# First layer and gate/up of a conditional residual network in one program, with two of the four token chunks one row tile behind

## What was changed

There is one program. Every buffer has a fixed place, and the buffers of gate/up share the places of the first layer. Banks are shared in the same way, and the wait for all stores between the two programs is gone.

- TensorE takes the pairs of row tile and chunk in the order of ORDER: chunks 0 and 1 of a row tile, then chunks 2 and 3 of the row tile before. Four pairs stand behind the last chunk 1.
- All four chunks of x are split by TensorE (transposes, then a subtraction with a negated identity) and ScalarE; for chunks 2 and 3 it was GpSimd that subtracted.
- The x operands of the first half are made by four VectorE operations on 128x2048 (x_sum) out of blocks loaded from XR_d into the place of x of chunks 0 and 1, and the last blocks come straight from the banks. XS_d is no longer written and read for this half.
- The first weights of gate/up are loaded and transposed, and their first parts split, ahead of the end of the first layer.

```diff
-                    for u in range(XFIRST, NX):
-                        gp.wait_ge(s_hiX, u + 1)
-                        gp.wait_ge(s_raw, u - XFIRST + 1)
-                        nc.gpsimd.tensor_tensor(xl[:, u // KD, u % KD, :], x1n_st[:, u % 2, :],
-                                                xh[:, u // KD, u % KD, :].bitcast(f32), ALU.subtract).then_inc(s_loP, 1)
...
-                    def pair_sums(k):
-
-                        r11, r12, r21, r22 = xsb[k % 2]
-                        dve.wait_ge(s_xsl[k % 2], 64 * (k // 2 + 1))
-                        dv.tensor_tensor(r11, r12, r11, ALU.subtract).then_inc(s_xs, 1)
-                        dv.tensor_tensor(r12, r22, r12, ALU.subtract).then_inc(s_xs, 1)
-                        dve.wait_ge(s_xs, 4 * k + 1)
-                        dv.tensor_tensor(r22, r22, r11, ALU.subtract).then_inc(s_xs, 1)
-                        dve.wait_ge(s_xs, 4 * k + 3)
-                        dv.tensor_tensor(r21, r21, r22, ALU.subtract).then_inc(s_xs, 1)
...
-                                if first and XFIRST + KD * c + k < NX:
-                                    x_group(XFIRST + KD * c + k)
-
-                            if c == 1 and left >= 2:
-                                lb_group(o + 2)
-                            if c == 2:
-                                if left >= 1:
-                                    w_groups(o + 1)
-                                if left >= 2:
...
+        ORDER = [(0, 0), (0, 1)]
+        for o in range(1, KD - 1):
+            ORDER += [(o, 0), (o, 1), (o - 1, 2), (o - 1, 3)]
+        ORDER += [(KD - 1, 0), (KD - 1, 1), (KD - 2, 2), (KD - 1, 2), (KD - 2, 3), (KD - 1, 3)]
+        TURN = {oc: i for i, oc in enumerate(ORDER)}
...
+        xh = place("xh1", [P, 7, KH, CH], f32r, XBYTES)
+        xl = place("xl1", [P, 7, KH, CH], f32r, 0)
+        xr = place("xr1", [P, 7, KH, CH], f32, 0)
...
+                sp.wait_ge(s_gat1, 3 * NB * 16)
+                load_bn(0)
+                load_adapters(KD - 1)
+                store_x1(LAST0)
+                stored(sp, TURN[KD - 2, 1] + 1)
+                load_raw(0, 0, KH, 0, s_x[0])
+                load_raw(1, 0, KH, 3, s_x[3])
+                load_raw(0, KH, KD - 1, 2, s_x[2])
+                store_x1(LAST1)
+                load_raw(1, KH, KD - 1, 6, s_x[6])
+                load_wn(1)
+                store_adapters(KD - 1)
+                store_x1(TURN[KD - 2, 2])
...
+                def nat_lo(u, end):
+                    if u + 1 < end:
+                        nat_hi(u + 1)
+                    act.wait_ge(s_neg, u + 1)
+                    nc.scalar.copy(lxl[u // KD][:, u % KD, :], bankN[u % 2]).then_inc(s_loX, 1)
...
+                out_x1(LAST1)
+                adapters_hi(KD - 1)
+                b_hi(0)
+                hi(2)
+                out_x1(TURN[KD - 2, 2])
+                x_hi(0, 0)
+                hi(3)
+                out_x1(TURN[KD - 1, 2])
+                x_hi(0, 1)
+                out_x1(TURN[KD - 2, 3])
+                x_hi(0, 2)
+                out_x1(TURN[KD - 1, 3])
+                x_hi(0, 3)
...
+                def x_sum(n):
+                    r = [xr[:, s, :, :] for s in range(7)]
+                    out_, a, b = ((T1, T3, R11), (T3, R22, T3), (T2, R22, T1), (T4, R21, T2))[n]
+                    if n == 0:
+                        dve.wait_ge(s_main, LAST1 + 1)
+                        dve.wait_ge(s_x[0], 16)
+                        dve.wait_ge(s_x[3], 16)
+                    if n == 1:
+                        dve.wait_ge(s_x[6], 16)
+                        dve.wait_ge(s_last, 2)
+                    if n == 3:
+                        dve.wait_ge(s_x[2], 16)
+                        dve.wait_ge(s_xsum, 3)
+                    elif n > 0:
+                        dve.wait_ge(s_xsum, 1)
+                    dv.tensor_tensor(r[out_], r[a], r[b], ALU.subtract).then_inc(s_xsum, 1)
...
+                adapters_lo(KD - 1)
+                b_lo(0)
+                lo(2)
+                x_sum(0)
+                x_lo(0, 0)
+                for n in range(1, 4):
+                    x_sum(n)
+                x_lo(0, 1)
...
+                def nat_step(u, end):
+                    c, k = u // KD, u % KD
+                    if u + 1 < end:
+                        nat_group(u + 1)
+                    if u in (1, XFIRST + 1):
+                        pe.wait_ge(s_lblo, 1 + u // XFIRST)
+                    if u >= 2:
+                        pe.wait_ge(s_loX, u - 1)
+                    for tt in range(TT):
+                        te.matmul(bankN[u % 2][:, tt * P:(tt + 1) * P], nat_tile(u, tt), ident[:, :],
+                                  is_transpose=True, start=tt == 0, stop=False)
+                    pe.wait_ge(s_hiX, u + 1)
+                    te.matmul(bankN[u % 2], minus[:, :], lxh[c][:, k, :], start=False, stop=True).then_inc(s_neg, 1)
...
+                        if o == 0 and c < 2:
+                            nat_step(XFIRST + KD * c + k, NX)
...
+                for o in range(KD - 1):
+                    main(TURN[o, 0])
+                    main(TURN[o, 1])
+                    if o == 0:
+                        pe.wait_ge(s_loX, NX)
+                    if o + 2 < KD:
+                        lb_group(o + 2)
+                    if o > 0:
+                        main(TURN[o - 1, 2])
+                    w_groups(o + 1)
+                    if o + 2 < KD:
+                        lora_delta(o + 2)
+                    adapters_tr(o)
+                    if o > 0:
+                        main(TURN[o - 1, 3])
+                main(LAST0)
+                main(LAST1)
+                adapters_tr(KD - 1)
+                for i in range(LAST1 + 1, NORD):
+                    main(i)
```

More of the change, by code:

```diff
@@ L90, in cond_resid_kernel @@
     XR_d = dram("XR_d", [NC, KD, P, CH], f32)
-    XS_d = dram("XS_d", [NC // 2, 4, KD // 2, P, CH], f32)
+    XS_d = dram("XS_d", [4, KD // 2, P, CH], f32)
     LT_d = dram("LT_d", [7, NC // 2, NJ, P, CH], f32)
@@ L113, in cond_resid_kernel @@
         half_of = keep("half_of", [P, CB], f32)
[L115 to L129, removed]
         s_x1tst = [sem(f"s_x1tst{i}", ctx) for i in range(2)]
@@ L767, in cond_resid_kernel, with place @@
-        shared.close()
+        st = ctx
+        XBYTES = 7 * KD // 2 * CH * 4
+        CBYTES = 2 * KD * CH * 4
+        base = -(-nc.sbuf_base // 32) * 32
+        keep("place", [P, (4 * CBYTES + 81408 + base - nc.sbuf_base) // 4], f32)
+        def place(name, shape, dt, at):
+            return nc.alloc_sbuf_tensor_at(name, shape, dt, offset=base + at)
+        S0 = 4 * CBYTES
+        lxh = [place(f"lxh{c}", [P, KD, CH], f32r, c * CBYTES) for c in range(NC)]
+        lxl = [place(f"lxl{c}", [P, KD, CH], f32r, c * CBYTES + CBYTES // 2) for c in range(NC)]
@@ new lines, in cond_resid_kernel @@
+        qa, qb, qc, nrm = (place(name, [P, D], f32, S0 + 4 * D * n)[:, :] for n, name in enumerate(("qa", "qb", "qc", "nrm")))
+        qsum = place("qsum", [P, D], f32, S0 + 16384)
+        eff = place("eff", [P, D], f32, S0 + 20480)
+        lw = place("lw", [P, D], f32, S0 + 24576)
+        la = place("la", [P, D], f32r, S0 + 28672)
+        xnat = place("xnat", [P, 2, TT, CH], f32, S0 + 32768)
+        W_AT = (52736, 60928, 40960)
+        lwh = [place(f"lwh{i}", [P, KD, P], f32r, S0 + W_AT[i]) for i in range(3)]
@@ new lines, in cond_resid_kernel @@
+        lwl = [place(f"lwl{i}", [P, KD, P], f32r, S0 + W_AT[i] + 4096) for i in range(3)]
+        x1t_st = place("x1t_st", [P, 2, CH], f32, S0 + 69120)
+        at_st = place("at_st", [P, NC, P], f32r, S0 + 73216)
+        bd_hi = place("bd_hi", [P, P], f32, S0 + 75264)
+        bd_lo = place("bd_lo", [P, P], f32, S0 + 75776)
+        abn = place("abn", [P, 3, P], f32, S0 + 76288)
+        ident = place("ident", [P, P], f32, S0 + 77824)
+        lb = place("lb", [P, 2, RL], f32, S0 + 78336)
+        minus = place("minus", [P, P], f32r, S0 + 78848)
@@ new lines, in cond_resid_kernel @@
+        lbT = place("lbT", [P, 2, P], f32r, S0 + 79360)
+        scale = place("scale", [P, KD, GR], f32, S0 + 80384)
+        rscale = place("rscale", [P, KD, GR], f32, S0 + 80640)
+        cb = place("cb", [P, LEVELS], f32, S0 + 80896)
+        cbt = place("cbt", [P, LEVELS], f32, S0 + 80928)
+        thr = place("thr", [P, LEVELS], f32, S0 + 80960)
+        step = place("step", [P, LEVELS], f32, S0 + 80992)
+        msk = place("msk", [P, 4 * CB], f32, S0 + 81024)
+        idx = place("idx", [1, NB], i32, S0 + 81056)
@@ new lines, in pb, with pb2 @@
+        def pb(name):
+            return st.enter_context(nc.psum_tensor(name, [P, CH], f32))
+        def pb2(name):
+            return st.enter_context(nc.psum_tensor(name, [P, 2, CH], f32))
+        bank1 = pb("bank1")
+        bankA = pb2("bankA")
+        bank7 = pb("bank7")
+        bank5 = pb("bank5")
+        bankC = pb2("bankC")
+        bankT = pb("bankT")
```

(203 more changed lines are left out.)

2657 lines of the change are left out of this document (1181 added, 1476 removed).

## What the kernel has to compute

```python
# x: (8, 256, 1024); first layer: weight (1024, 1024), lora rank 64
lora_delta = lora_B @ lora_A * (LORA_ALPHA / LORA_RANK)
wg = (weight + lora_delta).reshape(O, I // GROUP, GROUP)
normalized = wg / scale
idx = jnp.searchsorted(thresholds, normalized, side='left')     # 7 thresholds
w = (cb[idx] - normalized) + normalized
w_eff = (w * scale).reshape(O, I) + lora_delta
x = x + x @ w_eff.T
# second layer: F = 2752, all weights (F, 1024) or (1024, F)
gate = x @ W_gate.T + adapter(x, A_gate, B_gate)
up = x @ W_up.T + adapter(x, A_up, B_up)
act = silu(gate) * up
out = x + act @ W_down.T + adapter(act, A_down, B_down)
```

## The kernel as it stood

| what | value |
|---|---|
| median of three runs | 1760.45 us |
| profiled execution, its own time | 1760.91 us |
| its span | 1759.3 us |
| TensorE busy | 1623.1 us (92%) |
| VectorE busy | 1293.0 us (73%) |
| ScalarE busy | 553.8 us (31%) |
| GpSimd busy | 552.2 us (31%) |
| last matmul of the first layer starts | 257.51 us |
| first matmul of gate/up starts | 300.12 us |

### Profiler output for the unedited kernel

How to read it: one execution, slowest core, us unless ns; L and a number is a source line. 1 busy time by engine, 2 the same in 40 slices (tenths; PEclk the granted TensorE clock), 3 DMA queues, 4 the chain that set the end, 5 groups by cost and what they waited for, 6 DMA issues and landing times.

```text
span 1759.3 us, 21579 instructions
## 1 busy us (share of the span) xinstructions
PE 1623.1 (92%) x7120; PEld 1320.2 (75%) x7120; DVE 1293.0 (73%) x1756; ACT 553.8 (31%) x981; POOL 552.2 (31%) x415
## 2 busy tenths in 40 slices
PE   6799981699999999996889999999999899999999
PEld 5578860478888888874778888888767688888887
DVE  6999943778888888979678888887765665674342
ACT  5411110433333333334133333333331332332231
POOL 3930001135665555652145555544310000000000
PEclk9999995799999999998899999999999999999999
DMA  6573247536666777766357877754358876565463
GB/s 213 136 140 100 85 163 219 156 87 164 165 171 149 173 173 175 176 187 206 77 126 178 184 180 175 174 145 106 98 161 195 204 188 161 143 188 173 151 186 106
DMA packets 389278, 278.85 MB, mean 159 GB/s; under 512 B 229168, under 2 KB 303920, under 8 KB 389040
## 3 DMA queue, kind: packets, MB, share of 16 engines
q1 hardware_dynamic: 308144, 246.36, 53.2%
q10 hardware_dynamic: 78944, 25.32, 6.1%
q0 software_dynamic: 2080, 5.80, 1.8%
HBM read 177.28 MB, written 94.34 MB: 154 GB/s over the span
## 4 chain that ended last, share of the span: by engine, by line
PE 71%; DVE 4%; ACTq 2%; DMA 2%; SPq 2%; issue 1%; ACT 1%; DVEq 0%
PE bank L1746 19%; PE bankA L1746 13%; PE bankC L1746 12%; PE bank L1854 8%; PE bankA L1854 5%; PE bankC L1854 5%; PE bankT L1854 3%; ACTq L1387 2%; PE bankT L1790 1%; PE bankT L1791 1%; PE bankC L1759 1%; PE bankC L1772 1%; DMA ll<-LT_d 1%; SPq L1006 1%; DMA xl<-XS_d 1%
## 5 line engine op out<-in xcount | busy, mean ns | idle before, releaser
L1344 ACT CAST rh<-wt 128x512 fp32r<-128x512 f32 (+1 forms) x308 | 188.0, 611 | 511.2 <-PE bankA L1759 116.6
L1492 DVE TENSOR_TENSOR rl<-wt,rh 128x512 fp32r<-128x512 f32 (+1 forms) x308 | 265.6, 868 | 9.1 <-ACT rh L1344 9.1
L1746 PE MATMUL bank<-xh,rh 128*128 128x512 f32 (+1 forms) x528 | 208.9, 396 | 42.2 <-DVE xl L1499 42.2
L1592 DVE TENSOR_TENSOR ll<-ll,lh 128x512 fp32r<-128x512 f32 (+1 forms) x154 | 106.9, 696 | 173.4 <-ACT lh L1399 173.2
L1746 PE MATMUL bank<-xl,rh 128*128 128x512 f32 (+1 forms) x528 | 208.7, 395 | 0.0
L1746 PE MATMUL bank<-xh,rl 128*128 128x512 f32 (+1 forms) x528 | 208.6, 395 | 0.0
L1399 ACT CAST lh<-ll 128x512 fp32r<-128x512 f32 (+1 forms) x154 | 95.0, 620 | 306.2 <-DMA ll<-LT_d 216.1
L1746 PEld LDWEIGHTS bank<-xh,rh 128*128 128x128 f32 (+1 forms) x528 | 99.8, 189 | 65.1 <-issue 42.6
L1746 PE MATMUL bankA<-xh,rh 128*128 128x512 f32 (+1 forms) x352 | 138.2, 393 | 5.5 <-DVE xl L1499 5.5
L1746 PE MATMUL bankC<-xl,rh 128*128 128x512 f32 (+1 forms) x352 | 138.1, 392 | 0.0
L1746 PE MATMUL bankC<-xh,rh 128*128 128x512 f32 (+1 forms) x352 | 138.0, 392 | 0.0
(11 more groups left out here) (205 smaller groups left out, 3673.8 us busy)
## 6 DMA issues: line engine op xcount, KB each, us to landing
ll<-LT_d SPq DMA_DIRECT2D x140, 256.0 KB, 2.9
wn<-in_L_cond_W_gate_dram SPq DMA_DIRECT2D x80, 256.0 KB, 5.3
wn<-in_L_cond_W_up_dram SPq DMA_DIRECT2D x80, 256.0 KB, 5.1
RT_d<-dt SPq DMA_DIRECT2D x70, 256.0 KB, 3.2
ql<-RT_d SPq DMA_DIRECT2D x70, 256.0 KB, 3.7
LT_d<-ev ACTq DMA_DIRECT2D x60, 256.0 KB, 2.6
dn<-in_L_cond_W_down_dram SPq DMA_DIRECT2D x86, 128.0 KB, 3.8
LT_d<-s2a SPq DMA_DIRECT2D x40, 256.0 KB, 4.1
```

What stands on the lines that cost most here:

```text
L1344: nc.scalar.copy(rh[:, v % RING, 0:KH * rows], wsrc(RSRC[p], rows)).then_inc(s_hi, 1)
L1492: dv.tensor_tensor(rl[:, v % RING, 0:KH * rows], wsrc(RSRC[p], rows), rh[:, v % RING, 0:KH * rows].bitcast(f32), ALU.subtract).then_inc(s_ ...
L1592: dv.tensor_tensor(ll[0:rows, n % NL, :], ll[0:rows, n % NL, :].bitcast(f32), lh[0:rows, n % NL, :].bitcast(f32), ALU.subtract).then_inc(s ...
L1746: last = te.matmul(OUT[p][0:rows, :], a[:, u % RING, cols], b[:, OPND[p], k, :], start=first and k == ks[0] and n == 0, stop=k == KH - 1 a ...
```

## Measured

Faster: a run takes 2.6% less time than it did.

The changed kernel takes 1714.43 us (median of four runs, 1712.69 to 1715.04) against 1759.97 us; the ratio is 0.9735, with a 95% interval of 0.9717 to 0.9753. That is 45.5 us less. Its profiled execution took 1714.91 us, with a span of 1713.3 us.

A forecast was written before the change was run, and what follows sets the result against it. TensorE was taken to bound the kernel except at the seam, where VectorE then sets the pace. Steady state near 311 us and not 356 gave a 45 us gain: 1715 us predicted, range 1698 to 1734 us.

The forecast's parts named there:

- TensorE idle at the seam, with a ceiling of 73 us: Between first layer and gate/up: about 64 us idle, some 10 us lost to lower clock; gain at most near 73 us.
- The first layer ends later, by 8 us: First layer's end: two more matmul groups cost 11 us, 3 us credited for quantisation without GpSimd beside it; end near 266 us.
- VectorE sets the pace behind the last chunk 1, for 67 us, steady near 311 us: Head of gate/up: from about 244 us VectorE's sums, splits, adapter chains and weights take some 67 us; steady near 311, not 356.
- The strongest way to the other side: First layer: TensorE starved 6 us in each of six turns, seam returning at most 30 us: 1768 us; slower given 0.02.
- Behind the seam nothing changes: Gate/up after its head: the steady state was claimed to take the same time as before.

## Afterwards

### Why the prediction was right in size, and which steps of it missed

**The main cause.** The gain of 45.5 us is the head of gate/up, which took 97.9 us behind the end of the first layer and now takes 46.5. Two parts of it were shown by runs. The loads of the raw blocks of x now start under the last matmuls of the first layer: with these loads, and the casts that follow them, held back until all stores had landed, the changed kernel took 1736.91 us and not 1714.43, which is 22.5 us. The sums no longer go through DRAM ahead of a barrier: with the sums and their trip taken out of the kernel before, it took 1744.44 us and not 1760.61, which is 16.2 us. They are runs on two different kernels, and their sum, 38.7 us, leaves about 7 us. That rest probably falls where the kernel before waited for weights, adapter tiles and T2 (the second x operand) after its restart, which the changed kernel has in place beforehand; it was not isolated. Issuing the operand loads first in the kernel before gave nothing (1759.76 us), since the same queue then brought the up weights late.

**TensorE idle at the seam, with a ceiling of 73 us: borne out.** The prediction read 64 us of idle time and 10 us lost to the lower clock. In the head of gate/up TensorE was idle for 64.0 us and now for 17.7, which is 46.4 us less. It is busy for 28.84 us and not 33.88, with 111 matmuls against 110, at a granted clock of 0.82 and not 0.65: the clock gave back 5 us. Together that is the 51.4 us of the head. The end of the first layer, 4.9 us later, comes off.

**The first layer ends later, by 8 us: the sign was right, the size off.** I reckoned 11 us for two more groups of matmuls behind the last quantised tile, and these took 10.7 us. I credited 3 us for an earlier tile, and the tile came 5.8 us earlier (222.25 against 228.05 us), so the end moved only from 257.9 to 262.8 us. The credit was given to the wrong thing in part: with GpSimd's subtractions taken out of the kernel before, the last tile came only 2.3 us earlier. In the changed kernel the quantised second tile also waits for two chunks of matmuls and not three. With the chunks in plain order the tile came 2.3 us later than with the lag. The remaining 1.2 us are not explained, and are no more than the spread between two traces.

**VectorE sets the pace behind the last chunk 1, for 67 us, steady near 311 us: right in kind, and close in size by luck.** This is the step that went wrong inside. The last chunk 1 was done at 240.9 us and not 244, and from there to 309.3 us is 68.4 us. The terms of the prediction add up to 63.5 us (four sums 10.8, a wait of 4, 14 splits 20.7, two adapter chains 14, weights and evictions 14), not to the 67 it states. Of these, 59.5 us are work and 4 are waiting. VectorE was busy for 49.1 us and idle for 19.3:

- The work was too long in three terms: the four sums took 9.1 us, the 14 splits 17.4 us (20.7 was the number of the kernel before, where the first two took 4.48 us beside GpSimd), and the weights and evictions about 9 us. The two chains took 13.5 us, as reckoned.
- The waiting was too short. VectorE waited 5.6 us for the raw blocks, 6.4 us for TensorE's projection ahead of the second chain and 3.8 us for ScalarE ahead of T3 (the fourth operand), and the rest in small pieces. The last two of these waits the prediction put at nothing.

The wait at T3 comes from the order of SyncE's queue: one store of the first layer stood behind 16 small stores for the adapter, the copy of the last result waited for it, and the cast of T3 waited behind the copy. With that one store issued ahead of the small ones the changed kernel took 1708.99 us, 5.4 us less.

**What the lag (chunks 2 and 3 one row tile behind) does.** The prediction charged it with 11 us at the end and left open what it buys. With the chunks in plain order and all else of the change the kernel took 1714.36 us, the same. The first layer then ended 8.4 us earlier, and TensorE waited 8.8 us for the second operand. But the plain order doesn't have the wait for the store at T3, and the lag does. With the lag and that store issued first, the first sum starts at 245.76 us and T3 at 264.82; in plain order they start at 250.06 and 269.93. So the lag by itself is worth some 4 to 5 us (1708.99 against 1714.36 us, with a spread of 1.4 us in when the last quantised tile comes), and in the changed kernel the late store spends it. It is no part of the 45.5 us.

**The strongest way to the other side did not come.** The prediction feared that TensorE would wait 6 us for a quantised tile in each of six turns, 36 us in all, with only 30 us won at the seam. From its own terms that is 1766 us, not the 1768 it states. TensorE waited 9.4 us in all six turns together (6.6 of them in one), against 7.8 us in seven turns before.

**Behind the seam nothing changes: right.** It took 1403.2 us before and 1403.7 after.

The prediction of 1715 us compares two points, the steady state at 356 us before and at 311 us after, and both were nearly right (355.8 and 309.3). The second came out because several errors cancelled: too much work, too little waiting, a sum that doesn't add up, and a start taken 3.1 us too late.

### What to carry to other kernels

Where two stages are joined, find the engine whose chain leads into the second stage, and start its loads and its work under the tail of the first; matmuls more or fewer in that tail cost nothing as long as this chain is longer. Look for a by-product that goes out to DRAM just ahead of a barrier and comes back just behind it: here it cost 16.2 us. In one DMA queue each transfer is also a place in an order: moving operands forward moves weights back, and a store that frees a staging buffer can hold up an unrelated operand on other engines. When two orders of work take the same time, see whether one of them carries a wait that the other doesn't.

### What the runs showed of the hardware

VectorE operations took about twice as long while GpSimd subtracted blocks in SBUF beside them. In the kernel before, qsum (two inputs in SBUF) took 2.30 us and not 1.22, and the comparisons next to it (one input in SBUF) took 1.77 us and not 0.81. With GpSimd's subtractions taken out of that kernel, the same operations took 1.22 and 0.81 us. Timeline of VectorE in the kernel before, then in the kernel without the subtractions:

```profile
53.29 2.30 DVE L555 TENSOR_TENSOR qsum<-qsum,qc 128x1024 f32<-128x1024 f32 x1
55.51 1.77 DVE L541 TENSOR_SCALAR qb<-nrm,thr,step 128x1024 f32<-128x1024 f32 x1
```

```profile
50.56 0.81 DVE L534 TENSOR_SCALAR qb<-nrm,thr,step 128x1024 f32<-128x1024 f32 x1
51.28 1.22 DVE L548 TENSOR_TENSOR qsum<-qsum,qa 128x1024 f32<-128x1024 f32 x1
```

The Trainium skill, page "SBUF — State Buffer", section "Who interferes with whom", states that a VectorE instruction with two SBUF inputs contends with a GpSimd instruction that reads SBUF; the trace agrees for qsum.

There was also a weaker form, which I had not expected: while GpSimd only issued DMAs (in the changed kernel from 101.7 to 108.4 us), two of the three comparisons with one input took 1.4 us and not 0.81. In the kernel before, in such a stretch, two comparisons took 1.50 us and the additions next to them stayed at 1.21. That GpSimd's DMA issue is the cause was not tested by a run of its own. Timeline of VectorE in the changed kernel, then in the kernel before:

```profile
105.40 0.82 DVE L1383 TENSOR_SCALAR qa<-nrm,thr,step 128x1024 f32<-128x1024 f32 x1
106.12 1.41 DVE L1383 TENSOR_SCALAR qb<-nrm,thr,step 128x1024 f32<-128x1024 f32 x1
107.46 1.40 DVE L1383 TENSOR_SCALAR qc<-nrm,thr,step 128x1024 f32<-128x1024 f32 x1
```

```profile
93.86 1.50 DVE L541 TENSOR_SCALAR qc<-nrm,thr,step 128x1024 f32<-128x1024 f32 x1
95.28 1.21 DVE L555 TENSOR_TENSOR qsum<-qsum,qb 128x1024 f32<-128x1024 f32 x1
96.41 1.50 DVE L541 TENSOR_SCALAR qa<-nrm,thr,step 128x1024 f32<-128x1024 f32 x1
```

Issuing a DMA is not always short for SyncE. In the kernel before with all operand loads issued first, a 1 MB load took it 0.39 us to issue at 280.08 us, and 5.17 us at 291.00 us with six such loads issued ahead of it.
